# Mask additions shared out anew between three engines, and the shift rows turned one or two slots later, in a decoder layer

### What does this kernel compute?

```python
x = x + attn(layernorm(x))
# cross-attention, 16 heads of 16; the mask (times -1e9) is one for all heads
logits = qh @ kh.T / sqrt(16) + mask * NEG_INF_SCALE        # 16 x 2048 x 1601
x = x + merge(softmax(logits) @ vh) @ Wo + bo
# block with its own causal attention, 16 heads, then the experts
hidden = x + merge(softmax(causal(q @ k.T)) @ v) @ o_w + o_b
x = x + hidden + moe(layernorm(hidden))
```

### Which lines change?

In B, the second pair of heads goes the way of the first (ScalarE's copy, GpSimd's addition) in every slot whose number leaves 1 when divided by 3, as long as the slot is not in the last block: 65 of the 208 slots. In the last block's 13 slots both pairs are added by VectorE. ScalarE takes the exponentials of a slot with pair 1 first only where pair 0 alone went by GpSimd. In B and C, a block's shift rows are turned in the last slot before the block, ahead of that slot's second chunk product; before, it was three slots (B) or two (C) ahead of the block, behind the values. The counts that engines wait for follow.

```diff
@@ -447,7 +447,7 @@
                 return min(P, self.keys_len - kt * P)
 
             def shifts_in(self, slot):
-                found = [m for m in range(1, len(BLOCKS)) if self.first[m] - self.lead == slot]
+                found = [m for m in range(1, len(BLOCKS)) if self.first[m] - 1 == slot]
                 return found[0] if found else None
 
             def finished(self, slot, behind):
@@ -464,15 +464,16 @@
 
             def by_pool(self, slot, pair):
 
-                return pair == 0
+
+                return slot < self.first[-2] and (pair == 0 or slot % 3 == 1)
 
             def pool_count(self, slot, pair):
 
                 return sum(self.by_pool(s, p) for s in range(slot + 1) for p in range(2) if (s, p) <= (slot, pair))
 
-            def dve_count(self, slot):
-
-                return sum(not self.by_pool(s, 1) for s in range(slot + 1))
+            def dve_count(self, slot, pair):
+
+                return sum(not self.by_pool(s, p) for s in range(slot + 1) for p in range(2) if (s, p) <= (slot, pair))
 
             def steps(self, slot):
                 yield from (("score", item) for item in self.quarter(slot, 0))
@@ -482,12 +483,12 @@
                 if self.masked and slot:
                     yield "probs", slot - 1
                 yield from (("score", item) for item in self.quarter(slot, 1))
+                if self.shifts_in(slot) is not None:
+                    yield "shifts", self.shifts_in(slot)
                 yield "chunk", 1
                 yield from (("score", item) for item in self.quarter(slot, 2))
                 if slot >= self.lag:
                     yield "values", slot - self.lag
-                if self.shifts_in(slot) is not None:
-                    yield "shifts", self.shifts_in(slot)
                 yield from (("score", item) for item in self.quarter(slot, 3))
                 at = 1 if self.causal_keys else 3
                 if self.finished(slot, at) is not None:
@@ -612,7 +613,7 @@
                     elif slot and st.by_pool(slot - 1, what):
                         pe.wait_ge(st.copied, st.pool_count(slot - 1, what))
                     elif slot:
-                        pe.wait_ge(st.dve_added, st.dve_count(slot - 1))
+                        pe.wait_ge(st.dve_added, st.dve_count(slot - 1, what))
                     for r in (2 * what, 2 * what + 1):
                         mm = pe.matmul(pS[0:rows, r, 0:QB - off], st.keys[0:CROWS, GH * g + r, kt * P:kt * P + rows],
                                        st.q[0:CROWS, n % 3, r, off:QB], start=True, stop=not diagonal)
@@ -676,7 +677,7 @@
                     k = y_taken(act, st, y)
                     if what >= KC:
                         last = st.first[NG * (what // KC) - 1] + kt
-                        act.wait_ge(st.dve_added, st.dve_count(last))
+                        act.wait_ge(st.dve_added, st.dve_count(last, 1))
                         act.wait_ge(st.pool_added, st.pool_count(last, 1))
                     else:
                         act.wait_ge(part_last, N_CK + N_CQ)
@@ -696,12 +697,12 @@
                            .then_inc(st.probs, 1)
                 elif kind == "probs":
                     n, kt = st.chunk(what)
-                    for pair in (1, 0):
+                    for pair in (1, 0) if st.by_pool(what, 0) and not st.by_pool(what, 1) else (0, 1):
                         out = st.probs_of[0:st.rows(kt), what % 4, 2 * pair:2 * pair + 2, :]
                         if st.by_pool(what, pair):
                             act.wait_ge(st.pool_added, st.pool_count(what, pair))
                         else:
-                            act.wait_ge(st.dve_added, st.dve_count(what))
+                            act.wait_ge(st.dve_added, st.dve_count(what, pair))
                         act.activation(out, out, ACT.Exp, scale=-1.0).then_inc(st.probs, 1)
                 elif kind == "values":
                     n, kt = st.chunk(what)
@@ -757,14 +758,15 @@
                             dve.wait_ge(st.split, 4 * (n - 1))
                         dve.tensor_reduce(st.min[:, n % 2, :], st.part_min[:, n % 2, :, 0:len(st.pieces(n, tq))],
                                           AX.X, ALU.min).then_inc(st.min_ready, 1)
-                elif kind == "chunk" and what == 1 and st.masked and not st.by_pool(slot, 1):
+                elif kind == "chunk" and st.masked and not st.by_pool(slot, what):
                     n, kt = st.chunk(slot)
                     rows = st.rows(kt)
                     wait_freed(dve, st, "turn", KC * BLOCKS[n][0] + kt, 1)
                     if slot >= 4:
                         dve.wait_ge(st.values, slot - 3)
-                    dve.wait_ge(st.scores, 2 * slot + 2)
-                    dve.tensor_tensor(st.probs_of[0:rows, slot % 4, 2:4, :], pS[0:rows, 2:4, :],
+                    pair = slice(2 * what, 2 * what + 2)
+                    dve.wait_ge(st.scores, 2 * slot + what + 1)
+                    dve.tensor_tensor(st.probs_of[0:rows, slot % 4, pair, :], pS[0:rows, pair, :],
                                       mask_turned(kt)[0:rows, :].unsqueeze(1).to_broadcast([rows, 2, QB]), ALU.add)\
                        .then_inc(st.dve_added, 1)
                 elif kind == "heads":
```

### Where does the old version spend its time?

One profiled execution on the slowest core, in us unless ns is written; L12 is line 12 of the kernel. 1 busy time (PEld: TensorE's weight loads), 2 busy tenths in 40 slices (PEclk: granted clock), 3 DMA queues, 4 the chain that ended last, 5 costly groups with the idle time before them and its releaser, 6 DMA issues. The chain is left out here.

```text
span 2165.8 us, 29066 instructions
## 1 busy us (share of the span) xinstructions
PE 1758.4 (81%) x9640; PEld 834.5 (39%) x9640; DVE 1452.4 (67%) x3924; ACT 1135.1 (52%) x1434; POOL 823.9 (38%) x542
## 2 busy tenths in 40 slices
PE   5889878878878878888787578999999984399990
PEld 4556522222322232223222244433333333288880
DVE  5232389999899999999993768888888815011112
ACT  1221115878777877887888225666656670022220
POOL 3056143666566656665666441101010002400005
PEclk9999967999999999999998779999999995699995
DMA  5966144353322432242210142110100011155534
GB/s 158 107 223 243 49 128 119 84 169 106 87 78 70 114 86 70 72 115 75 78 31 1 51 139 60 42 37 19 33 20 10 1 46 56 43 204 200 183 135 117
DMA packets 138248, 197.99 MB, mean 91 GB/s; under 512 B 15266, under 2 KB 108842, under 8 KB 138111
## 3 DMA queue, kind: packets, MB, share of 16 engines
q1 hardware_dynamic: 133758, 185.21, 29.4%
q0 software_dynamic: 4352, 11.09, 1.7%
HBM read 157.73 MB, written 39.69 MB: 91 GB/s over the span
## 5 line engine op out<-in xcount | busy, mean ns | idle before, releaser
L592 PE MATMUL pT<-k_mem,qm_mem 115*128 115x400 bf16 (+5 forms) x1112 | 379.5, 356 | 94.8 <-DVE xnT L750 69.7
L617 PE MATMUL pS<-qm_mem,k_mem 115*128 115x512 bf16 (+2 forms) x1472 | 427.1, 370 | 3.2 <-ACT probsT_mem L695 1.1
L705 ACT ACTIVATE probsT_mem<-probsT_mem 128x1024 f32<-128x1024 f32 (+1 forms) x416 | 415.5, 1052 | 0.0
L750 DVE CUSTOM_DVE_ANT_0 pT<-pT,k_mem 128x400 f32<-128x400 f32 (+1 forms) x688 | 395.8, 606 | 21.7 <-PE pT L592 21.5
L632 PE MATMUL pV<-probsT_mem,v_aug 128*17 128x512 f32 (+4 forms) x2944 | 370.6, 575 | 13.6 <-ACT probsT_mem L705 12.2
L888 POOL TENSOR_TENSOR probsT_mem<-probsT_mem,x_mem 128x1024 f32<-128x1024 f32 x128 | 303.1, 2368 | 163.2 <-ACT probsT_mem L693 158.2
L695 ACT ACTIVATE probsT_mem<-pS 128x1024 f32<-128x1024 f32 (+3 forms) x320 | 273.2, 896 | 151.0 <-PE pS L617 80.5
L693 ACT ACTIVATE probsT_mem<-pS 128x1024 f32<-128x1024 f32 (+1 forms) x208 | 213.0, 1024 | 158.0 <-PE pS L617 157.7
L592 PEld LDWEIGHTS pT<-k_mem,qm_mem 115*128 115x128 bf16 x1112 | 101.8, 98 | 413.8 <-DVE xnT L750 230.3
L888 POOL TENSOR_TENSOR probsT_mem<-probsT_mem,xnT 128x1024 f32<-128x1024 f32 (+1 forms) x80 | 189.2, 2365 | 111.5 <-ACT probsT_mem L693 107.0
L592 PE MATMUL pM<-k_mem,qm_mem 115*128 115x400 bf16 (+4 forms) x552 | 197.2, 357 | 42.4 <-DVE xnT L750 33.8
(11 more groups left out here) (222 smaller groups left out, 2374.0 us busy)
## 6 DMA issues: line engine op xcount, KB each, us to landing
k_mem<-in_L_ffn_fc_w SPq DMA_DIRECT2D x32, 1024.0 KB, 8.2
k_mem<-mask SPq DMA_DIRECT2D x64, 400.5 KB, 3.2
k_mem<-mask SPq DMA_DIRECT2D x64, 400.0 KB, 3.2
k_mem<-in_mask_1x1xSxS_fk SPq DMA_DIRECT2D x16, 800.5 KB, 4.5
mask<-k_mem SPq DMA_DIRECT2D x16, 800.5 KB, 4.3
xnT<-mask SPq DMA_DIRECT2D x48, 256.0 KB, 3.5
qm_mem<-cq_parts SPq DMA_DIRECT2D x112, 64.0 KB, 2.9
k_mem<-fk_parts SPq DMA_DIRECT2D x112, 64.0 KB, 2.3
```

The costliest lines, as they stand in the source:

```text
L592: pe.matmul(y_bank(k)[:, 0:w], st.q[0:CROWS, n % 3, r, tq * P:(tq + 1) * P], st.keys[0:CROWS, GH * g + r, start:start + w], start=True, st ...
L617: mm = pe.matmul(pS[0:rows, r, 0:QB - off], st.keys[0:CROWS, GH * g + r, kt * P:kt * P + rows], st.q[0:CROWS, n % 3, r, off:QB], start=Tru ...
L705: act.activation(out, out, ACT.Exp, scale=-1.0).then_inc(st.probs, 1)
L750: dve.tensor_tensor_reduce(scores, scores, mask, 1.0, FAR, ALU.add, ALU.min, out)\
```

### How fast was the old version?

| | before |
|---|---|
| median of 3 runs (lowest to highest) | 2166.99 us (2166.0 to 2168.79) |
| profiled execution: time, span | 2167.46 us, 2165.8 us |
| TensorE, VectorE, ScalarE, GpSimd busy, share of the span | 81%, 67%, 52%, 38% |
| mean granted TensorE clock | 0.927 |
| L767, VectorE's additions, 208 | 156.5 + 98.0 us |
| L888, GpSimd's additions, 208 | 303.1 + 189.2 us |
| L693, ScalarE's copies, 208 | 213.0 us |

### Faster or slower?

Change in run time: +2.4%.

| | before | after |
|---|---|---|
| median (lowest to highest), 4 runs each | 2167.36 us (2166.0 to 2168.79) | 2219.7 us (2216.51 to 2221.17) |
| ratio, 95% interval | | 1.0239 [1.0222, 1.0257] |
| profiled execution, span | 2165.8 us | 2219.5 us |
| TensorE, VectorE, ScalarE, GpSimd busy | 81, 67, 52, 38% | 81, 64, 53, 43% |
| mean granted TensorE clock | 0.927 | 0.912 |

The kernel is 52.3 us slower. Where the time lies is read from the copy that ScalarE makes of each block's finished sums (one per block, 16 in each stage). The first fence has these rows of the kernel before (min/median/max ns, then the first and last start), the second those of the kernel after.

What follows compares the result with a forecast made beforehand. VectorE was taken to bound stage B, with ScalarE binding after the change. Savings of 42 us (moved pairs), 4 (last block) and 1 (later shift rows) summed to 47 us, giving 2120 us, range 2092 to 2150.

Steps and rivals of the forecast that it cites:

- the moved pairs: Stage B's full blocks: moving one VectorE addition in three gives 3.85 us a slot instead of 4.08, 42 us saved over 182 slots.
- the last block: Stage B's last block: without its copy ScalarE needs about 2.0 us, VectorE 2.45; 2.5 a slot, not 2.80, saves 4 us.
- the later shift rows: Shift turns, B and C: TensorE is spared the wait for the split minima; 1 us counted saved.
- the first step that failed: Shift turns: ScalarE's four copies still hold the shared banks, so only 1 us was counted saved.
- Its other half: Shift turns: turning the shift rows later spares TensorE the wait for the split minima.
- the second step that failed: B's full blocks: VectorE falls to 3.48 us a slot, ScalarE binds at 3.56; 3.85 estimated, 42 us saved.
- The wait that the prediction did name: Moved slots in B: GpSimd's two additions need 4.74 us, so ScalarE's exponential a slot later waits some tenths of a us.
- Stage C: Stage C: TensorE's, 427.38 of 450 us busy, so little was expected to change there.
- The other side: B's 65 moved slots: ScalarE's late pS copy stops TensorE, VectorE starves over 1.4 us each; about 2175 us; slower, chance 0.07.

### Why was the prediction wrong?

The prediction was 2120 us, 2092 to 2150, from three terms: 42 us saved by the moved pairs (the second pairs of heads, taken from VectorE to ScalarE and GpSimd), 4 by the last block, 1 by the later shift rows. Measured were 2219.7 us, 52.3 slower. One term was right, one had the wrong sign, and one missed what decided the outcome. Of the 100 us between forecast and result some 64 lie with the pairs and the last block (46 us saved were forecast; with only the shifts put back the kernel lost 17.6) and some 36 with the shifts (1 us saved was forecast; they cost 34.8 on top). In the other order the shifts weigh more: alone they cost 50.6 us, and the rest of the change added 1.7 to that.

**The main cause of the slower kernel: TensorE stands at every block's end, because ScalarE, late in its own order, holds the bank that the fourth shift turn needs (four turns go through three banks).** "ScalarE's four copies still hold the shared banks. I count 1 us saved" is the first step that failed. It saw the hold and did not ask where ScalarE would be in its order at that point, nor what stands behind the turns in TensorE's. Its other half came true: TensorE no longer waits for the split minima, 5.0 us over 739 us of stage B in the kernel before. The new place is ahead of the second chunk product (the scores of the slot's second pair of heads), and ScalarE reaches the copies only behind the exponentials of the slot before, which wait for GpSimd. Over the 739 us TensorE waited 36.0 us for ScalarE before its turns; in the kernel before, 1.9. With the shifts alone moved, the kernel before took 50.6 us more, and VectorE, which had been the fullest engine, waited 51.5 us in its additions for chunk products, before 9.9. With the whole change, but VectorE emptying the banks, it took 2167.78 us, 51.6 us less in the difference to before. That edit also spares ScalarE 64 copies of 0.57 us; how much of the gain is theirs was not measured. With the shifts in the same late slot, but behind the chunk product and the values, the loss fell from 52.3 to 27.6 us and the wait from 36.0 to 24.0: the price hangs on the place in the slot too.

**The stop costs more than its length, and TensorE comes back slowly.** With the shifts alone moved TensorE's wait for ScalarE grew by 22.8 us in those 739 us, the kernel by 50.6. At one such stop in the kernel after, TensorE was busy 0.39 us in a window of 4 us; the rows after it show the granted clock at 0.50, the lower of its two levels (1.2 of 2.4 GHz), and at 1.00 again from 747 us on:

```profile
737.00:741.00 4.00, 0.39 (x5) 0.20 (x4) 0.10 (x2) 3.98 (x6) 3.74 (x2) 0.76 0.13 53
742.00:745.50 3.50, 3.50 (x14) 0.61 (x13) 1.89 (x4) 0.52 (x2) 0.00 (x0) 0.50 0.00 0
747.00:755.00 8.00, 6.73 (x40) 1.84 (x42) 7.20 (x26) 7.33 (x9) 6.59 (x3) 1.00 0.49 117
```

Columns are the window, its width, then busy time of TensorE, its weight loads, VectorE, ScalarE and GpSimd, and the granted clock. The eight products that sum a chunk's values took 1.91 us there, not 1.05, and the mean clock of B's full blocks fell from 0.98 to 0.94. No run separates what the clock costs from what the late chunk product costs. The Trainium skill (TensorE: Matmul & The Clock Gate, "Part 1: The HAM clock gate (the "warmup" mystery)") says that the array runs at half its clock by default and that activity releases the full one; the trace agrees, at 0.50 behind the stop.

**The moved pairs did not save.** This is the second step that failed. The prediction took 1.222 us from VectorE in 65 slots, saw ScalarE at 3.56 us a slot as the new limit and allowed 3.85. By busy time that was near (with the shifts put back ScalarE worked 3.52 us a slot); as a time per slot it was not. In that kernel 13 blocks (169 slots, between ScalarE's copies of the finished sums) took 710.6 us, 4.20 a slot; in the kernel before, 692.4 or 4.10. Moved alone, the pairs cost 22.3 us. (The 42 us were also counted over 182 slots; the pairs moved lie in 195, which would make it 45.)

The wait that the prediction did name came in its size: with the shifts put back, ScalarE stood 45.4 us before exponentials for GpSimd, in 60 waits of 0.76 us, and "some tenths" had been allowed. Two waits of TensorE were not in the sum. The split of the minima stands behind the additions in GpSimd's order: with GpSimd's additions for the moved pairs cut to 32 of 512 columns, TensorE's wait for it fell from 15.9 to 3.6 us, and the kernel came out 16.4 us faster. That cut took ScalarE's wait away as well, to 0.6 us; but with VectorE emptying the banks ScalarE still stood 55.0 us for GpSimd, TensorE did not wait for the split, and the kernel was level with the one before. So the split fits as the dear one, without a run that isolates it. And ScalarE copies a moved pair out of pS, the chunk products' banks, only behind two exponentials; TensorE's next chunk product waited 35.8 us for those copies in all, 36.9 with the additions cut, 0.2 in the kernel before, in which VectorE added the second pair straight out of pS. That this second wait held the time at 2168 us is a reading of the trace and was not tested. The Trainium skill (GPSIMD Engine Reference, "4.1 Engine selection") puts GpSimd at about half of VectorE's pace for two inputs; the rows agree, 2.37 against 1.22 us, where VectorE takes one of its inputs from pS.

**The parts do not add up, and the trace offers a reason.** The shifts alone cost 50.6 us, the pairs 22.3, the last block gave 4.8: 68 us, where 52 were measured. With the pairs moved, the later shifts also do away with the 15.9 us wait for the split.

**The last block was right**: 4 us forecast; with it, and the shifts put back, 2183.03 us, without it 2187.79. **Stage C** (the causal attention) hardly moved, as forecast: 468.7 us before, 470.5 after.

**The other side was named, with too little behind it.** "ScalarE, stuck behind GpSimd's second addition, cannot copy pS out" gave 2175 us and a chance of 0.07. TensorE did come to wait for those copies, 35.8 us, but not for that reason: with the second additions cut it waited 36.9. What held the copies there was ScalarE's own order. The stop that made the kernel 52.3 us slower came from the shifts, which this rival left out.

### What carries over to other kernels?

An instruction's place in one engine's program is a place in every other engine's too: before moving it, find who frees the buffer that it needs, where that engine then is in its own order, and what stands behind it in the waiting one. Four tiles through a ring of three buffers make the fourth wait for a consumer, so such a step goes where its consumer is free to come at once, or to a consumer that is. Work taken from the busiest engine is saved only if the engine that takes it comes to it as soon; busy time per slot sets a floor, not the time.

### What was not expected of the hardware?

For three partitions of 512 f32 out of a bank, VectorE's cast took 0.69 us and ScalarE's copy 0.57, and ScalarE's copy of 128 such partitions 0.59, so neither is cheap for its few numbers. GpSimd's addition took 2.34 us with 65 partitions and 2.37 with 128, but 0.32 us with 64 instead of 1024 elements a partition: its time followed the elements in a partition, not the partitions. And at the stop of 3.6 us that ended at 741.1 TensorE's clock fell to half and stayed there until after 745 us, so that the work behind it ran at half speed for another 4 us.
